# Convolution on 8x16 pixel tiles with two DMA queues, and a feed-forward pass without GpSimd

## The edit

1. **Convolution on tiles.** The image is also laid out in tiles of 8 rows by 16 columns (`tile_x`, 128 partitions = one tile, 448 columns = 4 x 7 tiles of 16 images). A 31x31 kernel then reaches 5 x 3 neighbouring tiles: 15 matrices in place of the 26 of `q`, `r` and `p`. The products of even and odd sums, and GpSimd's work for them, are gone, as is `sum_taps`.
2. **Matrices made on the core.** The taps of a channel are loaded as 128 windows of 1920 elements, high and low. ScalarE copies the high half and VectorE the low half into the 15 matrices (`p_matrices`, two buffers).
3. **Layout moves by DMA.** ScalarE and VectorE write the halves of x by pixel (`pix_x`), from which the small kernel works; 8 DMAs a pair of channels carry them to `tile_x`. The large kernel's result goes back to pixels, turned, by another 8 DMAs a pair (`p_y_rows`), of 42-element runs.
4. **Pairs.** Centring, normalising, moments, variance and scaling are done for two channels at a time. Input is loaded a pair at a time on all 128 partitions (16 of them are zeros from the host), two pairs ahead.
5. **Two queues.** ScalarE issues the tap loads in the convolution; SyncE the rest, and also the four position-bias loads, now in steps 4 to 13 of the convolution.
6. **Statistics.** One 128-partition DMA a chunk. VectorE adds all four squares (two instructions of 896 columns), GpSimd none. TensorE sums 14 of 24 chunks with a pair added ahead on VectorE (before: 7). The weight preparation is cut into small pieces spread over the chunks, part of it on ScalarE; the last chain takes mean and square on ScalarE, with the root's table loaded ahead.
7. **Second feed-forward pass.** GpSimd has nothing in it. ScalarE evaluates the gelu of the middle third a second time, straight to float16; VectorE clips the first third to float16 and the last third in place; the rest is taken of two thirds; TensorE multiplies the last third in float32 and the others in two halves. `h` has three buffers.
8. **Small things.** The own tiles are copied and biased in one instruction each; two memsets of the first pass move to GpSimd.

The core of the diff (convolution, and the second feed-forward pass):

```diff
-        sp.dma_start(taps[c % RING][:, half, :], bass.AP(lines.tensor, lines.offset + half * C * LINE + c * LINE,
-                                                         [[1, PIX], [1, RUN]])).then_inc(t_loaded[c % RING], 16)
+        eng.dma_start(taps[c % RING][:, half, :], bass.AP(lines.tensor, lines.offset + (half * C + c) * LINE,
+                                                          [[STEP, TC], [1, TR], [1, RUN]])).then_inc(t_loaded[c % RING], 16)
...
+        def tiles_moved(eng, n, parities):
+            eng.wait_ge(lo_made, n + 1)
+            before(eng, large_made, 2 * (n - RING) + 2)
...
+            for j in range(CBLOCKS):
+                cols = min(TC, HW - TC * j)
+                for e in parities:
...
+                    eng.dma_start(bass.AP(to.tensor, to.offset + e * per + j * run, [[2 * per, cols * TR // 2], [1, run]]),
+                                  rows).then_inc(x_moved[n % RING], 16)
...
+            def large_kernel(c):
+                n, v = c // 2, c % 2
+                pe.wait_ge(hi_spread, c + 1)
+                pe.wait_ge(lo_spread, c + 1)
+                pe.wait_ge(x_moved[n % RING], MOVES * 16 * (n // RING + 1))
+                before(pe, y_copied, c - 1, 2)
...
+                for k, (a, b) in enumerate(BLOCK_SHIFTS):
...
+            def high_of(c):
+                act.wait_ge(t_loaded[c % RING], 32 * (c // RING + 1))
+                before(act, large_made, c - 1)
+                act.activation(spread_to(c, 0), every_shift(c, 0), ACT.Copy).then_inc(hi_spread, 1)
+            def load_next_taps(c):
+                if c + RING < C:
+                    act.wait_ge(hi_spread, c + 1)
+                    act.wait_ge(lo_spread, c + 1)
+                    load_taps(act, lines, channel_buffers, c + RING)
...
+            staggered(C, [(first_of_pair(prepare), PREPARE), (moments, MOMENTS), (first_of_pair(low_halves), PREPARE), (spread_low, SPREAD),
+                          (end_of_pair(finish), FINISH), (end_of_pair(variance), VARIANCE), (prepare_weights, 0)])
...
-                before(act, pool_lo_made, t - 1)
-                act.activation(h[:, t % 2], y1[:, t % 2, :, 0:TOKENS], ACT.Gelu, scale=scale[:, g:g + 1]).then_inc(active, 1)
+                before(act, through, t - RINGH + 1)
+                act.activation(h[:, t % RINGH], y1[:, t % 2, :, 0:TOKENS], ACT.Gelu, scale=scale[:, g:g + 1]).then_inc(active, 1)
+                act.activation(h_hi[:, t % RINGH, 1, :], y1[:, t % 2, 1, 0:TOKENS], ACT.Gelu, scale=scale[:, g:g + 1]).then_inc(hi_active, 1)
...
+                pe.wait_ge(clipped, t + 1)
+                pe.matmul(y2[:, t % 2, 0:TOKENS], w2_last[:], h[:, t % RINGH, HALVED, :], start=False, stop=True).then_inc(through, 1)
```

## The program it belongs to

```python
# x: (16, 96, 56, 56) float32
x = channel_layernorm(x)                       # over the 96 channels of each pixel
x = x + bn(dwconv(x, w_large))                 # depthwise 31x31, batch statistics over all 16 images
      + bn(dwconv(x, w_small))                 # depthwise 5x5
x = x + ffn(layernorm(x))                      # weights reduced to signs per group, absmax scaling
                                               # per group of 3 images, 96 -> 384 -> 96, gelu
x = x + window_attention(layernorm(x))         # 7x7 windows, 12 heads, relative position bias
x = x + mixture(layernorm(x))                  # 4 experts, two kept per token, 96 -> 384 -> 96
```

## Baseline

| | |
|---|---|
| median of 2 runs | 2094.38 us (2091.22 and 2097.53) |
| profiled execution, its own time | 2083.29 us |
| its span on core 3 | 2081.6 us (cores from 2039.7 to 2081.6) |
| statistics, from the start to 134.6 us | 134.6 us |
| convolution, 134.6 to 1160.5 us | 1025.9 us |
| first feed-forward pass, 1161.7 to 1263.3 us | 101.6 us |
| second feed-forward pass, 1264.3 to 1443.3 us | 179.0 us |
| joining, attention, gates, experts | the rest, to 2081.6 us |

### One profiled run, no edit

The page is one execution under the profiler, slowest core; times in us unless marked ns, Lnnn a source line. Parts: engine busy times, 40 slices in busy tenths (PEclk is TensorE's granted clock), DMA queues, the critical chain, the costliest instruction groups (busy, mean ns, idle before and its releaser), DMA issues. The chain is left out here.

```text
span 2081.6 us, 43498 instructions; the slowest of 8 cores (2039.7 to 2081.6 us)
## 1 busy us (share of the span) xinstructions
PE 1726.2 (83%) x16602; PEld 1376.8 (66%) x16602; DVE 1381.4 (66%) x3307; ACT 862.9 (41%) x1487; POOL 938.4 (45%) x1178
## 2 busy tenths in 40 slices
PE   6659888989998999989889587674688888589998
PEld 3348787878888988988888353332466666475665
DVE  7954554555755555655555696766688888576887
ACT  2421222222222222222222464442577777457776
POOL 5732333334533444343334675887244444432333
PEclk9889999999999999999999798987698888758999
DMA  8899899989889898989895000000000000002221
GB/s 222 196 220 220 215 210 234 226 221 234 220 240 248 214 252 235 240 234 221 232 237 147 1 1 0 1 1 0 1 2 2 2 2 2 2 3 60 66 59 50
DMA packets 176144, 269.23 MB, mean 129 GB/s; under 512 B 13092, under 2 KB 147752, under 8 KB 175714
## 3 DMA queue, kind: packets, MB, share of 16 engines
q1 hardware_dynamic: 173432, 262.46, 49.6%
q10 hardware_dynamic: 2506, 3.99, 0.7%
HBM read 261.72 MB, written 4.69 MB: 128 GB/s over the span
## 5 line engine op out<-in xcount | busy, mean ns | idle before, releaser
L466 PE MATMUL p_qr_bank<-p_x_hi,taps 128*128 128x208 f16 (+5 forms) x1728 | 439.2, 261 | 17.7 <-DVE p_x_lo L574 17.7
L467 PE MATMUL p_qr_bank<-p_x_lo,taps 128*128 128x208 f16 (+5 forms) x1728 | 444.8, 261 | 0.0
L468 PE MATMUL p_qr_bank<-p_x_hi,taps 128*128 128x208 f16 (+5 forms) x1728 | 438.9, 261 | 0.0
L564 DVE TENSOR_TENSOR p_cent<-x_c,pix_mean 128x448 f32<-128x448 f32 x96 | 66.9, 697 | 302.4 <-DMA x_c<-in_x_pix 302.4
L441 POOL TENSOR_TENSOR p_q_plus_r<-p_qr 128x224 f32<-128x224 f32 x96 | 62.1, 647 | 415.5 <-ACT p_qr L536 415.5
L528 ACT ACTIVATE p_x_hi<-p_norm 128x448 f16<-128x448 f32 x96 | 55.4, 577 | 427.2 <-DVE p_norm L568 425.4
L466 PE MATMUL p_p_bank<-p_s_hi,sum_taps 128*128 128x176 f16 (+4 forms) x864 | 211.2, 247 | 0.0
L467 PE MATMUL p_p_bank<-p_s_lo,sum_taps 128*128 128x176 f16 (+4 forms) x864 | 210.1, 247 | 0.0
L468 PE MATMUL p_p_bank<-p_s_hi,sum_taps 128*128 128x176 f16 (+4 forms) x864 | 208.9, 247 | 0.0
L466 PEld LDWEIGHTS p_qr_bank<-p_x_hi,taps 128*128 128x128 f16 x1728 | 180.3, 104 | 22.8 <-issue 18.4
L1689 POOL TENSOR_TENSOR a_p_lo<-a_p_f,a_p_hi 128x384 f16<-128x384 f32 x128 | 114.2, 912 | 165.6 <-ACT a_p_f L1556 164.9
(11 more groups left out here) (358 smaller groups left out, 5127.2 us busy)
## 6 DMA issues: line engine op xcount, KB each, us to landing
taps<-lines SPq DMA_DIRECT2D x192, 738.0 KB, 8.2
sum_taps<-sum_lines SPq DMA_DIRECT2D x96, 576.0 KB, 12.3
p_x_in<-in_x_pix SPq DMA_DIRECT2D x48, 392.0 KB
x_c<-in_x_pix SPq DMA_DIRECT2D x192, 98.0 KB
m_gates<-gates SPq DMA_DIRECT2D x16, 588.0 KB, 5.1
x<-in_x_rev SPq DMA_DIRECT2D x12, 672.0 KB, 15.9
out<-x SPq DMA_DIRECT2D x16, 147.0 KB, 4.3
a_index<-in_rel_index ACTq DMA_DIRECT2D x1, 1200.5 KB
```

The source lines that it names most:

```text
L466: pe.matmul(out, t_hi, hi, start=first, stop=False)
L467: pe.matmul(out, t_hi, lo, start=False, stop=False)
L468: return pe.matmul(out, t_lo, hi, start=False, stop=last)
L564: dve.tensor_tensor(cent[:], x_c[:, u, :], pix_mean[:], ALU.subtract).then_inc(centred, 1)
```

## Measured

The kernel now needs 15.8% less time.

The changed kernel takes 1752.91 us (median of 11 runs) against 2078.84 us (median of 10 of the kernel before, on the same chip): the ratio is 0.8424, with a 95% interval of 0.8389 to 0.8459. The profiled execution took 1751.29 us, its span on core 2 is 1749.6 us. Of the 332 us between the two spans the statistics gave 37.1, the convolution 233.9, the first feed-forward pass with its barriers 3.4, the second 56.7, the rest 0.9. The forecast had 18, 226, 1 and 45. In some executions the cores of one die run slower at a lower granted clock; ratios and rows are of undisturbed executions or, for e6, of the four cores of its undisturbed die.

A forecast was written before the change was run, and what follows sets the result against it. Convolution was taken as bound by DMA, statistics by DMA then VectorE, with GpSimd busy 148 of the second pass's 179 us. Savings of 226, 18, 45 and 1 from 2083.3 gave 1793, forecast as 1800 us, range 1740 to 1895.

The forecast's parts named there:

- the forecast's own case: Whole kernel: a time of 1765 to 1845 us, with chance 0.56.
- rival (c): Whole kernel better than taken: period 7.7 us, statistics at 107, pass 2.7 a tile, 1742 us; chance 0.18.
- What bounded before: Convolution of the kernel before: bound by DMA at 10.57 us a channel, VectorE waiting 302.4 us for `x_c`.
- Convolution, DMA: Convolution after the change: 1.787 MB a channel, which DMA moves in 7.2 to 8.6 us, taken as 7.9.
- Convolution, TensorE: Convolution after the change: TensorE needs 8.1 us a channel, or 7.7 if the leftover belongs to the odd runs.
- TensorE sets the pace, 0.2 us above DMA: Convolution: TensorE's 8.1 us a channel sets the period, with DMA close behind at 7.9.
- Start and end of the block: Convolution's ends: 10 us at the start, with tile moves behind the first taps, and 12 us at the end.
- The other engines: Convolution: ScalarE 5.3 us a channel, VectorE 5.9 to 6.2, GpSimd about 2; none reaches 8.1.
- rival (e): Convolution: ScalarE's two tap loads block at 4.2 us an issue, period 13, whole 2270 us; chance 0.02.
- rival (b): Convolution: an engine's order becomes the bound, period 9 to 9.5 us, whole 1885 to 1935 us; chance 0.10.
- Statistics: 117 us, bounds 105 and 128: Statistics block: last chunk taken at 107 us at 227 to 249 GB/s, end at 117, a gain of 18 us.
- Second pass: 2.95 us a tile: Second feed-forward pass: three engines at about 2.6 us plus air, 134 us against 179, a gain of 45.

The follow-up runs named there:

- e6: Changed kernel with the last of the large kernel's three products (high matrix by low half of x) left out: 1762.43 us, ratio 0.8478.
- e7: Changed kernel with two of three products and the large result moved in runs of 336 bytes instead of 168: 1722.35 us, ratio 0.8304.
- e3: Changed kernel with half of each later tap load left out, from channel 3 on: 1731.34 us, ratio 0.831.
- e8: Changed kernel with SyncE's first tile moves ahead of some tap loads, and next small taps ahead of the result's moves: 1746.06 us, ratio 0.8409.
- e4: Changed kernel with the convolution's tap loads issued by SyncE instead of ScalarE, so one queue: 1760.71 us, ratio 0.8445.
- e5: Changed kernel with each statistics chunk loaded by two DMAs cut by partitions (72 and 56, then 64 and 64): 1775.57 us in one run.
- e9: Changed kernel with two 128-partition DMAs a statistics chunk, and the second feed-forward pass without its low-half products: 1728.43 us in one run.
- e2: Kernel before with its input in runs of 7168 bytes, still two DMAs of 56 partitions a chunk: ratio 1.002.
- e1: Changed kernel with the input channel by channel again, runs of 1792 bytes instead of 7168 in the statistics: ratio 0.841.

## Looking back

### Why the prediction was right and wrong

The forecast was 1800 us and the range 1740 to 1895; the time is 1753. It lies in the range, but below the forecast's own case (1765 to 1845): rival (c), 1742 with a period of 7.7, statistics at 107 and 2.7 us a tile, comes nearest, with chance 0.18.

**What bounded before.** Right as far as shown: VectorE's waits for `x_c` are gone with the bytes, and where no wait comes between, the period is TensorE's. No run took bytes alone from the kernel before.

**Convolution, DMA: 7.9 us, between 7.2 and 8.6.** Right, if e6 shows DMA and not SyncE's queue: with TensorE relieved the period is 7.68 us, and DMA moved 225 to 235 GB/s on the eight cores, at the lower edge of the 226 to 249 that I took. The price of the 168-byte runs was one of its terms, put at their bytes, 0.33 us for 448. e7 shows 0.17 to 0.38 us for taking away 224 at the same bytes. If each run costs the same beside its bytes, 448 of them cost 0.34 to 0.76 us more than their bytes, by this estimate 0.7 to 1.1 in all: more than I took, and about the bound of 1.0. The Trainium skill (DMA: Bandwidth & Descriptors, Specifications) asks for 512 bytes or more, and the runs agree in direction. I had priced that rule at three times the bytes, 0.66 us more; the runs leave room for two to somewhat over three times.

**Convolution, TensorE: 8.1 us.** Too high by 0.4: it is 7.70. The step that failed is the split of the 0.92 us left over in the channel of before. I charged it by instruction; it went with the odd runs, the lower of the two bounds (7.7), which I had named and not taken. The starts in the two traces bear it out. Before, from 1132 to 1141 us, products of 176 and 208 columns (runs of 11 and 13) take 8 to 15 ns more than their columns at 0.19 us for 448, which makes about 0.54 us a channel. After, from 855 to 863 us, no form of the large kernel takes more than 1 ns over its columns.

**"TensorE sets the pace, 0.2 us above DMA".** Not so. e3 and e6 show 7.68 us with either relieved. Relieving either of a quarter of its work gives about 12 us on the mean core, little more than two executions of one kernel differ, since the other is there at once. When both are full each late transfer costs: 7.80 on the mean core and 7.92 on the slowest. That the block's 792 us came out near the forecast's 800 is in part luck: that loss covers half of what the period was overrated by, and a start that was 12 us too short in the sum covers most of the rest. The DMA share that I promised, 0.8, was wrong with it: it is 1.02.

**Start and end of the block.** The start took 21.9 us (97.5 to 119.4), not 10: the first tiles waited 12.1 us for the loads issued ahead of them. I had named that queue (4.6 MB, 20 us), and underrated it. e8 shows that another order doesn't help. The end is 9.1 us, forecast 12.

**The other engines.** ScalarE's matrix copy is 1.80 (forecast 1.81), VectorE's 1.14 (forecast 1.6 to 1.9). SyncE's issues were put at 7.5 us a pair and take 12.2, since a move takes 0.66 to 0.75 us and not 0.41 to 0.43; over many pairs it is 13 to 14. In the changed kernel 2 to 3 us of cover are left where I counted 9, and in e4 and e6 none. ScalarE's two tap loads take 1.19 us (0.82), far from rival (e)'s 3.5 each. Engine order, rival (b), shows nowhere in the steady part: TensorE's only wait put down to `p_matrices` is at the block's first large product, on core 7 (11.7 us), where the other cores wait for the tiles.

**Statistics: 117 us, bounds 105 and 128.** Wrong, 97.5, outside the bounds, and the largest miss (19 us). The step is "at 227 to 249 GB/s the last chunk lands at 102 to 111 us": I took the rate of the loads on 56 partitions for those on 128, which run at 300. From the last square on the chain is as forecast, 10 us. e5 bears out that the loads made this difference.

**Second pass: 2.95 us a tile.** Too high. TensorE's 2.7 stood in the sum, and I added air for three engines at 2.6. There was none to add: its first layer's products start 2.69 us apart a tile, and the pass took 122.3 us, just under the bound of 123. VectorE had 2.2 us a tile to do, and ScalarE's 2.64, added up from records, is 2.30 back to back (e9).

**Small terms.** The bias loads cost nothing, the rest of the program changed by 0.9 us. The first pass gained about 3 us with its barriers where I had 1.

But for the start and the price of the short runs, the misses in the sum lie on one side: I took the dearer value for TensorE's leftover, for the rate of the loads and for the pass. That put the sum, 1793, 42 us above the profiled execution.

### What to carry to other kernels

Add up each engine's time and DMA's separately, and the issues of each queue as well. Where two sums come out within a few per cent, expect little from relieving one of them, and add a few per cent for their waits on each other. Let DMAs into on-chip memory cover all 128 partitions, also where that moves padding: it gave more here than longer runs or fewer DMAs. Where one engine is always busy and its buffers are three deep, as in the second pass here, forecast its own sum, without air.

### What the hardware showed that I had not expected

- DMA writes to 56, 64 or 72 partitions moved 207 to 227 GB/s, to 128 partitions 270 to 300, with DMA shares of 0.82 to 1.01 in the one case and 0.91 to 0.96 in the other (e2, e5 and e1, e9). In the convolution, with its mix of moves and loads, it is 223 to 243, with one queue or two.
- With two queues the DMA share reads up to 1.04 at 233 GB/s, and with one 0.97 at 223 (e4, 600 to 831 us). In the statistics it is 0.92 at 300 GB/s and 1.01 at 221 (e5). So a share near 1 goes with very different rates, and doesn't say what the engines could move.
- After a wait of 12.5 us TensorE's products of 448 columns started 0.32 and 0.38 us apart in place of 0.19 (e8): the wait is paid again in clock.
- On ScalarE the durations in the records overlap when instructions follow back to back: the three of a tile last 0.86, 0.87 and 1.62 us in e9 and follow each other after 0.52, 0.52 and 1.26. In the changed kernel, where ScalarE has gaps, the same three last 0.63, 0.62 and 1.38.
- VectorE copies 1920 float16 values in 1.14 us, ScalarE in 1.80.
